# A state-space layer on one core: how the normalized rows go to memory and come back

**Trace summary.** How to read it: one execution, slowest core, us unless ns; L and a number is a source line. 1 busy time by engine, 2 the same in 40 slices (tenths; PEclk the granted TensorE clock), 3 DMA queues, 4 the chain that set the end, 5 groups by cost and what they waited for, 6 DMA issues and landing times.

```text
span 727.7 us, 16291 instructions
## 1 busy us (share of the span) xinstructions
PE 661.6 (91%) x4488; PEld 426.4 (59%) x4488; DVE 668.8 (92%) x2109; ACT 499.7 (69%) x1156; POOL 158.4 (22%) x325
## 2 busy tenths in 40 slices
PE   5787999999999999999999999999999999996776
PEld 4673666565566666565666656566666566663332
DVE  4066999999999999999999999999999999999995
ACT  2664777766778776667777766778686667777532
POOL 0222322312122122122212212122221212223100
PEclk9988999999999999999999999999999999999978
DMA  4277888877777887777788877677887777788800
GB/s 134 69 172 179 190 205 192 191 166 174 173 173 169 194 197 168 178 168 169 169 193 191 181 176 174 165 170 177 193 192 175 167 178 163 172 192 197 191 1 14
DMA packets 32329, 121.77 MB, mean 167 GB/s; under 512 B 3736, under 2 KB 16280, under 8 KB 20008
## 3 DMA queue, kind: packets, MB, share of 16 engines
q1 hardware_dynamic: 32304, 121.47, 72.4%
HBM read 110.97 MB, written 10.49 MB: 167 GB/s over the span
## 4 chain that ended last, share of the span: by engine, by line
PE 79%; ACT 7%; DMA 5%; DVE 4%; issue 3%; SPq 1%; ACTq 0%; DVEq 0%
PE pc L333 15%; PE py L401 13%; PE pg L322 9%; PE pg L413 9%; PE pv L434 7%; PE pv L381 4%; PE pc L336 4%; PE py L390 4%; PE pv L358 3%; PE pv L364 3%; ACT xh L633 3%; PE pv L343 3%; DVE pre L525 2%; DMA xt<-in_xT 2%; PE pv L350 2%
## 5 line engine op out<-in xcount | busy, mean ns | idle before, releaser
L525 DVE SCALAR_TENSOR_TENSOR pre<-h,ad,xv 128x256 f32<-128x256 f32 x768 | 346.8, 492 | 7.3 <-ACT xv L687 7.2
L687 ACT ACTIVATE xv<-xv,bc 128x512 f32<-128x512 f32 x384 | 264.6, 732 | 2.7 <-DMA xv<-xn_scratch 2.7
L533 DVE TENSOR_SCALAR h<-pre 128x256 f32<-128x256 f32 x1024 | 262.1, 297 | 0.0
L401 PE MATMUL py<-h,cw 128*32 128x512 f32 x1024 | 140.2, 620 | 12.7 <-DVE h L533 12.7
L333 PEld LDWEIGHTS pc<-diag,xr 128*128 128x128 f32 x1024 | 122.4, 193 | 26.8 <-issue 26.6
L333 PE MATMUL pc<-diag,xr 128*128 128x128 f32 x1024 | 133.6, 279 | 1.4 <-ACT xr L599 1.2
L525 DVE SCALAR_TENSOR_TENSOR pre<-h,ad,pv 128x256 f32<-128x256 f32 x256 | 110.9, 474 | 25.9 <-PE pv L381 25.8
L820 POOL TENSOR_TENSOR zx<-zs,cols 128x128 f32<-128x128 f32 x96 | 47.6, 521 | 207.5 <-ACT zs L659 207.5
L322 PEld LDWEIGHTS pg<-xt,win 128*128 128x128 f32 x512 | 62.8, 200 | 35.5 <-issue 22.8
L322 PE MATMUL pg<-xt,win 128*128 128x128 f32 x512 | 69.1, 291 | 11.9 <-DMA rows<-in_rows 7.6
L596 ACT ACTIVATE xr<-pg 128x512 f32<-128x512 f32 x32 | 19.1, 598 | 79.8 <-PE pg L322 79.7
(11 more groups left out here) (66 smaller groups left out, 731.7 us busy)
## 6 DMA issues: line engine op xcount, KB each, us to landing
xv<-xn_scratch SPq DMA_DIRECT2D x96, 1024.0 KB, 11.1
xn_scratch<-xn SPq DMA_DIRECT2D x128, 48.0 KB
xt<-in_xT SPq DMA_DIRECT2D x32, 128.0 KB, 14.2
xtb<-in_xT SPq DMA_DIRECT2D x32, 128.0 KB, 2.6
out<-fin SPq DMA_DIRECT2D x32, 128.0 KB, 2.0
win<-in_w_in SPq DMA_DIRECT2D x2, 512.0 KB, 4.9
wout<-in_w_out SPq DMA_DIRECT2D x1, 512.0 KB, 5.7
rows<-in_rows SPq DMA_DIRECT2D x1, 100.0 KB
```

The source lines that it names most:

```text
L401: mm = pe.matmul(py[k % 2][32 * q:32 * q + 32, :], c_of[:, 128 * r + 32 * q:128 * r + 32 * q + 32], h[:, (4 * r + q) % 8, :], start=False, ...
L525: dve.scalar_tensor_tensor(out=pre[:, half], in0=h[:, (s - 1) % 8, half], scalar=ad[k % 2][:, s:s + 1], in1=v[:, half], op0=ALU.mult, op1= ...
L533: dve.tensor_scalar(h[:, s % 8, half], pre[:, half], -CLIP, CLIP, ALU.max, ALU.min).then_inc(s_h[e], 1)
L687: act.activation(xv[j][:, n, :], xv[j][:, n, :], ACT.Copy, scale=bc[j][:, 0, s:s + 1]).then_inc(s_v, 1)
```

**Starting point.**

| | before |
|---|---|
| median of 3 runs | 730.0 us (729.74 to 732.71) |
| profiled execution, its span | 729.62 us, 727.7 us |
| busy: TensorE, VectorE, ScalarE, GpSimd | 91%, 92%, 69%, 22% |
| mean granted TensorE clock | 0.979 |
| packets of the transfers, as a share of 16 engines' span | 72.4% |
| chain that ended last: TensorE, ScalarE, DMA, VectorE | 79%, 7%, 5%, 4% |
| xn loads: issues, size, median to landing | 96, 1024 KB, 11.1 us |
| xn stores: issues, size | 128, 48 KB |

**Computes.**

```python
xr, gate = split(x @ W_in.T); xr = xr + t_emb[:, None, :]
xc = silu(causal_conv_4_taps(xr) + b_conv)
xn = layernorm(xc) * ln_g + ln_b
Bm, Cm, dt = split(xn @ W_xproj.T, 3)
dt = tanh(dt @ W_dt.T + b_dt) * 0.01
Ad = 1 + dt * -tanh(A_log)
Bd = Bm * minimum(norm(xn), 1)
def step(h, ad, bd, xt, ct):                     # one step for each token, in order
    h = clip(h * ad[:, :, None] + bd[:, :, None] * xt[:, None, :], -10, 10)
    return h, einsum('bd,bdh->bh', ct, h)
y = scan(step) + D * xn
out = x + (y * silu(gate)) @ W_out.T
```

**Patch.** The scratch tensor holds all 128 rows of a chunk in the order of the partitions, those of the first four steps too. One transfer of 256 KB stores them, where four of 48 KB stood. Each of the twelve later steps is loaded by a transfer of its own: 8 rows of 2 KB, each to 16 partitions, 256 KB, where one transfer brought four steps as 8 rows of 8 KB. Each load waits until the scan has read what its own place held two chunks before. ScalarE still waits once for four steps, now for the four transfers.

```diff
-        xs_dram = nc.dram_tensor("xn_scratch", (NCH, NB, COPIED, DI), F32, kind="Internal").ap()
+        xs_dram = nc.dram_tensor("xn_scratch", (NCH, 128, DI), F32, kind="Internal").ap()
...
-                rows = xs_dram[bass.ds(num(i, k), 1)].rearrange("o b (r q) n -> (o q) r b n", q=4)
-                for q in range(4):
-                    sp.dma_start(rows[q], xn[k % 2][32 * q + NB:32 * q + 32, :]).then_inc(s_scr[k % 2], 16)
+                sp.dma_start(xs_dram[bass.ds(num(i, k), 1)].rearrange("o p n -> (o p) n"), xn[k % 2][:, :]
+                             ).then_inc(s_scr[k % 2], 16)
 
             def load_xv(i, k):
                 j = k % 2
-                for r in range(3):
-                    stored, read = ready_values(sp, turn(i, k, 64, 64), num(i, k, T, 4 * r + 8 - 2 * T))
+                for s in range(DIRECT, T):
+                    stored, read = ready_values(sp, turn(i, k, 16, 16), num(i, k, T, s + 1 - 2 * T))
                     sp.wait_ge(*READY)
-                    if r == 0:
+                    if s == DIRECT:
                         sp.wait_ge(s_scr[j], stored)
                     if from_chunk(i, k, 2):
                         sp.wait_ge(s_pre[1], read)
-                    part = xs_dram[bass.ds(num(i, k), 1)].rearrange("o b (r m) n -> (o r) b (m n)", r=3)[r]
-                    sp.dma_start(xv[j][:, 4 * r:4 * r + 4, :].rearrange("p m n -> p (m n)"), bcast(part, 0, NS)
-                                 ).then_inc(s_xv[j][r], 16)
+                    at = 32 * (s % 4) + NB * (s // 4)
+                    rows = xs_dram[bass.ds(num(i, k), 1)].rearrange("o p n -> (o p) n")[at:at + NB, :]
+                    sp.dma_start(xv[j][:, s - DIRECT, :], bcast(rows, 0, NS)).then_inc(s_xv[j][s // 4 - 1], 16)
...
-                    act.wait_ge(s_scr[k % 2], turn(i, k, 64))
+                    act.wait_ge(s_scr[k % 2], turn(i, k, 16))
...
-                    act.wait_ge(s_xv[j][n // 4], turn(i, k, 16, 16))
+                    act.wait_ge(s_xv[j][n // 4], turn(i, k, 64, 64))
```

**Predicted.** It took TensorE and VectorE to bound the steady stage, so only the start could move: some 3 us less idle time plus up to 2 us of clock, taken as 5 us, gave 725.0 us, range 721.5 to 730.5.

**Effect.** Faster: a run takes 0.64% less time than it did.

| | before | after |
|---|---|---|
| median | 730.39 us (729.53 to 732.71, 10 runs) | 726.07 us (724.35 to 727.48, 10 runs) |
| ratio, 95% interval | | 0.9936 (0.9923 to 0.995) |
| profiled execution, its span | 729.62, 727.7 us | 724.72, 722.8 us |
| transfers' packets, share of 16 engines | 72.4% | 63.3% |
| chain: TensorE, ScalarE, DMA | 79%, 7%, 5% | 84%, 8%, 1% |

The kernel became 4.3 us faster. The page after shows the transfers nearly gone from the chain that ended last, and more than twice as many packets (74928, where there were 32304) taking less of the engines' time (queue: packets, MB, share of 16 engines; issues: count, KB each, median us to landing).

The account below looks back on a forecast made before the run.

Parts of the forecast that it names:

- The main cause: Start: TensorE idles 4.4 us until xt for chunk 4 lands, then its projection takes 3.78 us where the steady takes 2.0.
- The loop: Steady stage: TensorE and VectorE busy 9.00 of 9.00 us, so an earlier store and twelve issues change nothing.
- the estimated 8: Steady stage: twelve issues at 0.60 us each, about 8 us of a 21 us chunk, changing nothing.
- the loads land some 6 us before ScalarE wants them: Steady stage: the loads were read as landing some 6 us before ScalarE wants them.
- The rate of 2 KB packets: Loads: 2 KB packets not slower than 8 KB; small packets alone ran 109 GB/s at share 0.40, 272 at full share.
- The other side of the prediction: Loop: 2 KB packets 30% slower, 3 MB about 19 us, xt late each time, some 745 us; chance of slower 0.10.
- About 64 us: Start: landing of xt for chunk 4, 67.20 us before; TensorE's idle time then shrinks by some 3 us.
- 2.2 us for one issue in place of four: Start: the store of chunk 0, ending at 31.15 us before, ends about 2.2 us sooner.
- 0.5 to 1 for one transfer: Start: the next store, landing at 50.25 us before, gains 0.5 to 1 us more as one transfer.
- The sum: Start: some 3 us less TensorE idle time and up to 2 us of clock; 5 us, at most about 6.5.
- up to 2 of clock: Start: projection of chunk 4 ran evidently at a lower clock; the clock gives back up to 2 us.
- a shift that stays to the end: After the start the chain is TensorE's own, so the gain of 5 us stays to the end.

**Why the prediction was right.**

**The main cause.** At the start TensorE waited 4.4 us for xt of chunk 4 (the transposed rows of x, the input of that chunk's projection), a 128 KB transfer that stood in the queue behind 3 MB of loads of xn (the normalized rows), and after this pause the projection took 3.78 us instead of 2.05, which is the lower of the two clock levels (1.2 instead of 2.4 GHz): the mean granted clock was 0.70 from 62 to 72 us. With the change xt lands at 58.7 us instead of 67.2, TensorE is ready for it at 62.9, the clock is 1.00 in the same stretch, and the next projection starts 6.1 us sooner. That this wait is the whole gain is shown by the kernel before with nothing changed but the order of issue, xt ahead of the loads of xn in every chunk: its stores and loads are as slow as ever, and it took 725.4 us (ratio to before 0.9925, 0.9908 to 0.9941), where the change took 726.1 (0.9936, 0.9923 to 0.995).

**The loop.** The prediction held that an earlier store and faster loads are worth nothing there, since TensorE and VectorE are full. Right: 21 us of the loop hold 20.0 us of TensorE before and 20.1 after, while the share of the transfers fell from 0.79 to 0.67. A projection in the middle leads by the same 6.1 us as the one near the start. The twelve issues take 10.0 us of a 21 us chunk there, not the estimated 8, and cost nothing either. That the loads land some 6 us before ScalarE wants them was not measured; but in the whole kernel before it waited for them once, 2.7 us at the start, and after not at all.

**The rate of 2 KB packets.** It took 272 GB/s at a full share from a stretch with small transfers alone, against about 220 for the 8 KB packets. The number came out: the loads after ran at 264 at a share of 1.04. That it is so near is in part luck, since the stretch held x for the gate, the stores and the output, and no load of rows repeated for 16 partitions. Twelve loads of the same 256 KB with packets of 8 KB (they put other rows on the partitions; sizes and order are as before) ran at 221, and that kernel took 731.7 us, no gain; so the rate goes with the packet's size and not with the number of transfers. The other side of the prediction, packets 30% slower and 745 us, did not come: they are faster.

**When xt comes.** "About 64 us" was mis-sized: it landed at 58.7, 8.5 us sooner than before where 3 were predicted. The sum took 2.2 us for one issue in place of four and 0.5 to 1 for one transfer, and let the rest take as long as before. One miss is the store. Counted from the issue of the first store, the kernel with the change's store alone, whose loads ran at 232 GB/s, began the loads of chunk 1 5.8 us sooner than before and had xt 5.4 us sooner (35.8 us, before 41.2). Before, the four stores of chunk 1 were still on their way when the loads in front of them were through, at a share of only 0.17, and landed at 50.25; this tail is gone with the one store. The other is the rate: that of 2 KB packets had been read, but was not put into the sum, and with the faster loads on top xt came 3.2 us sooner still (32.6). Neither miss cost anything in the total, because TensorE is not ready before 62.9: past that point an earlier xt is worth nothing. This is also why the parts don't add: the change's store alone (with loads of the same sizes that read rows of other steps) took 726.7 us and its loads alone 725.6, each about the gain of both together.

**The sum.** Predicted were 5 us, some 3 of waiting and up to 2 of clock, at most 6.5 in all, and a shift that stays to the end. Won by the second projection were 6.1 us: the whole wait of 4.4 us, and 1.7 us in the projection, which runs at the full clock. The shift did not quite stay. In the last chunk but one, behind a wait of TensorE for VectorE in both kernels (3.5 us after, 3.7 before), the gate's matmuls and their neighbours lost 1.3 us: the gate took 3.78 us after and 3.09 before. So 4.9 us were left in the spans and 4.3 in the medians; that the predicted 5 is so near is in part luck, since the larger gain at the start and the loss at the end nearly cancel. Whether the change leads to this loss is open: with the store alone, and with xt ahead in every chunk, this gate took 3.78 us as well, with the loads alone 2.87.

**What an experiment got wrong on the way.** Putting one xt ahead, that of chunk 4, was expected to give all of the gain and gave none that is clear of noise (730.2 us, ratio 0.9986, 0.9968 to 1.0004): the queue stayed late, 2.7 us of waiting came back at xt of chunk 5, and its projection took 3.78 us again. The wait belongs to a queue that is behind, not to one transfer.

**What to carry to other kernels.**

A small transfer that an engine waits for shouldn't be issued behind megabytes that nobody wants yet; where one queue serves all, the order of issue was worth as much here (0.9925 of the time before) as faster stores and loads in front of it (0.9936). Before adding up what the parts of a change win, look at when the waiting engine is ready: beyond that the parts don't add. And look at the start of a pipelined kernel by itself: the loop's shares showed no sign of a wait that cost 6 us once.

**What the runs showed of the hardware.**

How full a transfer kept the 16 engines depended on its pattern, not on its size alone. With 256 KB stored to one piece of memory the store took 2.1 us; with the same rows put 4 by 32 into memory it took 6 us at a share of 0.24. With that store, loads whose source was 4 by 8 rows made the kernel 1.65 times as long, at a share of 26.9%, other transfers included. The four stores of the kernel before, 3 by 8 rows each, ran at a share of 0.17 once the loads were done (before, busy time by stretch):

```profile
47.90:49.30 1.40, 1.40 (x8) 1.40 (x8) 0.72 (x2) 0.57 (x1) 1.36 (x3) 0.50 0.17 66
```

The Trainium skill has the rule, in "DMA: Bandwidth & Descriptors", section "Why a DMA increments its semaphore by 16 and not by 1": the number of engines is the largest up to 16 that divides the size of the slowest dimension of both sides. By that rule these would be 4, 4 and 3 engines, an estimate of 0.25, 0.25 and 0.19 for the shares; the measured 0.24, 0.27 and 0.17 are near it, though no run here shows the engines one by one.

Packets of 2 KB moved the same 3 MB faster than packets of 8 KB, 264 GB/s against 221 to 232, at a full share, with each row read for 16 partitions. Why was not tested.
